# The out-projection of a Mamba-2 block takes its contraction blocks in pairs

## The diff under test

Blocks 0 to 5 and 8 to 15 are taken in pairs: TensorE waits for the operands of both blocks, and then makes the six products of a row tile in succession. Blocks 6 and 7 stay single. Each of `g_hi`, `g_lo` and the out-projection's weight parts has four buffers in place of two; those with numbers 2 and 3 lie in the memory of the chunks' buffers (`m_t`, `xdec`, `state`) and wait for the group's last chunk.

```diff
@@ buffers
-        m_t = [sb(f"m_t{s}", [P, 2, UC], F32) for s in range(2)]
-        xdec = [sb(f"xdec{s}", [P, UC], F32) for s in range(2)]
-        state = [sb(f"state{s}", [P, UC], F32) for s in range(2)]
+        with ExitStack() as chunks:
+            m_t = [chunks.enter_context(nc.sbuf_tensor(f"m_t{s}", [P, 2, UC], F32)) for s in range(2)]
+            xdec = [chunks.enter_context(nc.sbuf_tensor(f"xdec{s}", [P, UC], F32)) for s in range(2)]
+            state = [chunks.enter_context(nc.sbuf_tensor(f"state{s}", [P, UC], F32)) for s in range(2)]
+
+        g_hi += [sb(f"g_hi{s}", [P, BANK], F32R)[:, :] for s in (2, 3)]
+        g_lo += [sb(f"g_lo{s}", [P, BANK], F32R)[:, :] for s in (2, 3)]
+        o_hi = [w_hi[s][:, :] for s in range(2)] + [sb(f"o_hi{s}", [P, BANK], F32R)[:, :] for s in (2, 3)]
+        o_lo = [w_lo[s][:, :] for s in range(2)] + [sb(f"o_lo{s}", [P, BANK], F32R)[:, :] for s in (2, 3)]
...
+        BLOCKS = [[0, 1], [2, 3], [4, 5], [6], [7]] + [[k, k + 1] for k in range(G, 2 * G, 2)]
@@ split_hi (weights, ScalarE); split_lo follows with the same buffer
-                s = n % 2
+                s = n % 2 if n < 2 * UT else n % 4
-                wait(act, s_mm, JW * J + n - 1)
+                if n in (2 * UT + 2, 2 * UT + 3):
+                    act.wait_ge(s_yd, done8(J, 1, NC))
+                else:
+                    wait(act, s_mm, JW * J + n - (3 if n < 2 or n > 2 * UT + 3 else 1))
@@ product_hi (gated rows, ScalarE); product_lo follows with the same buffer
-                    wait(act, s_mm, JW * J + (2 * UT if k >= 2 else 0) + k - 1)
+                    if k < 2:
+                        wait(act, s_mm, JW * J - 2 + k)
+                    elif k < 4:
+                        act.wait_ge(s_yd, done8(J, 1, NC))
+                    else:
+                        act.wait_ge(s_mm, JW * J + 2 * UT + k - 3)
@@ out-projection, TensorE
-                    for k in range(2 * G):
-                        half, i = divmod(k, G)
-                        if k == G:
-                            pe.wait_ge(s_rv, J + 1)
-                            pe.wait_ge(s_dexp, done8(J, 1, NC))
-                        pe.wait_ge(s_glo, 16 * J + k + 1)
-                        pe.wait_ge(s_lo, JW * J + 2 * UT + k + 1)
+                    for blocks in BLOCKS:
+                        for k in blocks:
+                            if k == G:
+                                pe.wait_ge(s_rv, J + 1)
+                                pe.wait_ge(s_dexp, done8(J, 1, NC))
+                            pe.wait_ge(s_glo, 16 * J + k + 1)
+                            pe.wait_ge(s_lo, JW * J + 2 * UT + k + 1)
                         for t in range(4):
-                            if k == 0 and t == 3:
+                            if blocks[0] == 0 and t == 3:
                                 pe.wait_ge(s_y1, done8(J, 1, NC))
-                            last = out_rows(pe, banks(4 - 4 * half + t), g_hi[k % 2], g_lo[k % 2],
-                                            w_hi[k % 2], w_lo[k % 2], tok(t), i == 0, i == G - 1)
-                        last.then_inc(s_mm, 1)
-                        if k == AHEAD:
+                            for k in blocks:
+                                half, i = divmod(k, G)
+                                last = out_rows(pe, banks(4 - 4 * half + t), g_hi[k % 4], g_lo[k % 4],
+                                                o_hi[k % 4], o_lo[k % 4], tok(t), i == 0, i == G - 1)
+                                if t == 3:
+                                    last.then_inc(s_mm, 1)
+                        if AHEAD in blocks:
```

More of the change, by code:

```diff
@@ L900, in heads @@
         sq_acc = sb("sq_acc", [P, L], F32)
-        g_hi = [sb(f"g_hi{s}", [P, BANK], F32R) for s in range(2)]
-        g_lo = [sb(f"g_lo{s}", [P, BANK], F32R) for s in range(2)]
+        g_hi = [sb(f"g_hi{s}", [P, BANK], F32R)[:, :] for s in range(2)]
+        g_lo = [sb(f"g_lo{s}", [P, BANK], F32R)[:, :] for s in range(2)]
         rs = sb("rs", [P, NC], F32)
         nwt = sb("nwt", [P, 2 * UP], F32)
+        with ExitStack() as chunks:
[6 more added lines that the diff above has]
+        o_lo = [w_lo[s][:, :] for s in range(2)] + [sb(f"o_lo{s}", [P, BANK], F32R)[:, :] for s in (2, 3)]
         s_raw, s_cpar = a["hs_raw"], a["hs_cpar"]
@@ L1039, in split_hi @@
             def split_hi(act, J, n):
-                s = n % 2
+                s = n % 2 if n < 2 * UT else n % 4
                 act.wait_ge(s_raw[n % 4], 16 * (JW // 4) * J + 16 * (n // 4 + 1))
-                wait(act, s_mm, JW * J + n - 1)
+                if n in (2 * UT + 2, 2 * UT + 3):
+                    act.wait_ge(s_yd, done8(J, 1, NC))
+                else:
+                    wait(act, s_mm, JW * J + n - (3 if n < 2 or n > 2 * UT + 3 else 1))
                 if n < 2 * UT:
-                    ins = act.activation(w_hi[s][:, :], w_raw[n % 4][:, :], ACT.Copy)
+                    ins = act.activation(o_hi[s], w_raw[n % 4][:, :], ACT.Copy)
                 else:
                     i = (n - 2 * UT) % G
-                    ins = act.activation(w_hi[s][:, :], w_raw[n % 4][:, :], ACT.Copy, scale=nwt[:, i:i + 1])
+                    ins = act.activation(o_hi[s], w_raw[n % 4][:, :], ACT.Copy, scale=nwt[:, i:i + 1])
                 ins.then_inc(s_hi, 1)
             def split_lo(dve, J, n):
-                s = n % 2
+                s = n % 2 if n < 2 * UT else n % 4
                 dve.wait_ge(s_hi, JW * J + n + 1)
                 if n < 2 * UT:
-                    ins = dve.tensor_tensor(w_lo[s][:, :], w_raw[n % 4][:, :], w_hi[s][:, :].bitcast(F32),
+                    ins = dve.tensor_tensor(o_lo[s], w_raw[n % 4][:, :], o_hi[s].bitcast(F32),
                                             ALU.subtract)
@@ L1058, in split_lo @@
                     i = (n - 2 * UT) % G
-                    ins = dve.scalar_tensor_tensor(w_lo[s][:, :], w_raw[n % 4][:, :], nwt[:, i:i + 1],
-                                                   w_hi[s][:, :].bitcast(F32), ALU.mult, ALU.subtract)
+                    ins = dve.scalar_tensor_tensor(o_lo[s], w_raw[n % 4][:, :], nwt[:, i:i + 1],
+                                                   o_hi[s].bitcast(F32), ALU.mult, ALU.subtract)
                 ins.then_inc(s_lo, 1)
@@ L1169, in product_hi @@
                     half, i = divmod(k, G)
-                    wait(act, s_mm, JW * J + (2 * UT if k >= 2 else 0) + k - 1)
+                    if k < 2:
[4 more added lines that the diff above has]
+                        act.wait_ge(s_mm, JW * J + 2 * UT + k - 3)
                     act.wait_ge(s_xg, tile4(J, 0, max(i, UP - 1)) + 1)
-                    act.activation(g_hi[k % 2][:, :], hsc[:, i, half * BANK:(half + 1) * BANK], ACT.Copy)\
+                    act.activation(g_hi[k % 4], hsc[:, i, half * BANK:(half + 1) * BANK], ACT.Copy)\
                        .then_inc(s_ghi, 1)
@@ L1310, in product_lo @@
                     dve.wait_ge(s_ghi, 16 * J + k + 1)
-                    dve.tensor_tensor(g_lo[k % 2][:, :], hsc[:, i, half * BANK:(half + 1) * BANK],
-                                      g_hi[k % 2][:, :].bitcast(F32), ALU.subtract).then_inc(s_glo, 1)
+                    dve.tensor_tensor(g_lo[k % 4], hsc[:, i, half * BANK:(half + 1) * BANK],
+                                      g_hi[k % 4].bitcast(F32), ALU.subtract).then_inc(s_glo, 1)
                 def rows_ahead(J, k):
```

## The computation

```python
proj = hidden_states @ in_proj_w.T
gate, hBC, dt = jnp.split(proj, [INTER, INTER + CONV_DIM], axis=-1)
...
y = (Y_diag + Y_off).reshape(b, L, H, P) + D_res
xg = y.reshape(b, L, INTER) * jax.nn.silu(gate)
xr = xg.reshape(b, L, G, INTER // G)
xr = xr * jax.lax.rsqrt(jnp.mean(xr * xr, axis=-1, keepdims=True) + EPS)
normed = xr.reshape(b, L, INTER) * norm_weight
return normed @ out_proj_w.T          # 1024 x 8192 by 8192 x 512
```

## Where the time went without the edit

| what | value |
| --- | --- |
| median of 3 executions | 1974.6 us (1974.3 to 1975.12) |
| the profiled execution's own time | 1975.63 us |
| its span in the trace | 1973.8 us |
| TensorE matmul busy | 1890.7 us, 96% |
| VectorE busy | 1386.8 us, 70% |
| ScalarE busy | 1100.9 us, 56% |
| GpSimd busy | 514.8 us, 26% |
| out-projection products, high by high (L68) | 512, 205.2 us busy |

### Its profile

The page is one execution under the profiler, slowest core; times in us unless marked ns, Lnnn a source line. Parts: engine busy times, 40 slices in busy tenths (PEclk is TensorE's granted clock), DMA queues, the critical chain, the costliest instruction groups (busy, mean ns, idle before and its releaser), DMA issues. The chain is left out here.

```text
span 1973.8 us, 29951 instructions
## 1 busy us (share of the span) xinstructions
PE 1890.7 (96%) x10834; PEld 1532.5 (78%) x10834; DVE 1386.8 (70%) x1644; ACT 1100.9 (56%) x1368; POOL 514.8 (26%) x369
## 2 busy tenths in 40 slices
PE   6798999999999999999999999999999999989997
PEld 5687877887788778877887788778877887767886
DVE  7765778577857785779577857786779677973236
ACT  4543676467645764576467646764676467653133
POOL 1340342034203420342044204320432043300001
PEclk9998999999999999999999999999999999989999
DMA  2365534342434343434343434343434443521122
GB/s 93 97 184 160 164 102 148 118 145 100 150 119 145 99 145 123 144 100 145 121 147 100 144 119 149 100 145 119 144 101 144 123 139 100 191 81 38 48 70 80
DMA packets 121791, 240.96 MB, mean 122 GB/s; under 512 B 18560, under 2 KB 45824, under 8 KB 121664
## 3 DMA queue, kind: packets, MB, share of 16 engines
q1 hardware_dynamic: 119280, 235.27, 37.9%
q0 software_dynamic: 2384, 3.94, 0.6%
HBM read 221.33 MB, written 17.83 MB: 121 GB/s over the span
## 5 line engine op out<-in xcount | busy, mean ns | idle before, releaser
L60 PE MATMUL psum<-xT_hi,w_hi 128*128 128x512 f32 x1256 | 515.1, 410 | 26.5 <-DVE w_lo L1055 10.4
L62 PE MATMUL psum<-xT_hi,w_lo 128*128 128x512 f32 x1256 | 495.1, 394 | 0.0
L61 PE MATMUL psum<-xT_lo,w_hi 128*128 128x512 f32 x1256 | 494.4, 394 | 0.0
L1407 POOL TENSOR_TENSOR hsc<-hb,cpar 128x1024 f32<-128x1024 f32 x64 | 137.4, 2146 | 887.2 <-ACT hb L1144 887.2
L1258 DVE SCALAR_TENSOR_TENSOR hb<-psum,cpar,hb 128x1023 f32<-128x1023 f32 x189 | 242.2, 1282 | 129.1 <-ACT hb L1125 124.6
L60 PEld LDWEIGHTS psum<-xT_hi,w_hi 128*128 128x128 f32 x1256 | 238.5, 190 | 98.1 <-issue 21.8
L62 PEld LDWEIGHTS psum<-xT_hi,w_lo 128*128 128x128 f32 x1256 | 238.3, 190 | 52.8
L61 PEld LDWEIGHTS psum<-xT_lo,w_hi 128*128 128x128 f32 x1256 | 239.0, 190 | 44.8
L1227 DVE TENSOR_TENSOR m_t<-m_t,bcg 128x1024 f32<-128x1024 f32 x128 | 186.3, 1455 | 92.1 <-ACT m_t L1083 91.3
L68 PE MATMUL psum<-w_hi,g_hi 128*128 128x512 f32 x512 | 205.2, 401 | 3.7 <-DVE g_lo L1311 2.9
L1078 ACT ACTIVATE psum<-psum 128x1024 f32<-128x1024 f32 x128 | 129.5, 1012 | 131.5 <-PE psum L1453 131.5
(11 more groups left out here) (169 smaller groups left out, 3071.6 us busy)
## 6 DMA issues: line engine op xcount, KB each, us to landing
bcg<-bcg_scratch SPq DMA_DIRECT2D x128, 768.0 KB, 5.0
w_raw<-w_main SPq DMA_DIRECT2D x256, 256.0 KB, 2.7
edec<-ecs_scratch SPq DMA_DIRECT2D x224, 128.0 KB, 4.4
w_raw<-w_ffn SPq DMA_DIRECT2D x22, 256.0 KB, 2.6
w_raw<-w_down SPq DMA_DIRECT2D x22, 256.0 KB, 2.5
w_raw<-w_bcdt SPq DMA_DIRECT2D x17, 256.0 KB, 2.9
bcg_scratch<-hb SPq DMA_DIRECT2D x8, 512.0 KB, 3.4
bcg_scratch<-pb_st SPq DMA_DIRECT2D x8, 512.0 KB, 3.6
```

The lines of the kernel that those rows point to most:

```text
L60: pe.matmul(out, w_hi[:, w], x_hi[:, kc, cols], start=(kc == 0), stop=False)
L61: pe.matmul(out, w_hi[:, w], x_lo[:, kc, cols], start=False, stop=False)
L62: last = pe.matmul(out, w_lo[:, w], x_hi[:, kc, cols], start=False, stop=(kc == KC - 1))
L1407: pool.tensor_tensor(hsc[:, 4 * q + i, :], hb[i % 2][:, :], cpar[:, 4 * q + i, TAPS + 1:TAPS + 2].to_broadcast([P, L]), ALU.mult).then_inc ...
```

## Measured

Change in run time: +1.2%.

The changed kernel takes 1996.64 us (median of 4, 1995.6 to 1999.94) against 1974.45 us before (median of 4): a ratio of 1.0115, with a 95% interval of 1.0103 to 1.0128. It is slower by 22 us. The profiled execution took 1999.94 us, and its span is 1998.1 us.

The account below looks back on a forecast made before the run. TensorE was taken as the limit within the out-projection. A start 2.65 us later outweighs the old stops avoided: 2.4 us a head group, 19 us for eight, giving 1994 us, slower by 1.0%, range 1988 to 1999 us.

Parts of the forecast that it names:

- later pairs: Out-projection, blocks 2 to 5: pairs start when their last operand is ready, at 532.5 and 538.45 after a first at 526.57.
- Old stops avoided: Before blocks 2 and 4 of the out-projection: pairs avoid most of the stops, some 1.0 us a group.
- net loss of 2.4: Out-projection up to block 6: its start moves from 541.7 to 544.1, 2.4 us for each head group.
- six products in succession: Out-projection bank changes: no cost there to save, since that start too comes 0.23 us after the one before.
- The turn into the feed-forward: Ahead of the feed-forward: the weights come some 0.6 us later.
- the late start: Out-projection start: the first pair needs block 1's low weight half, so TensorE starts 2.65 us later.

## Review

### Why the forecast of a slower kernel was right, and what it left out

The forecast was slower by 1.0%, 1994 us in a range of 1988 to 1999. Measured were 1996.64 us, slower by 1.15%.

**Main cause.** Taking blocks 0 and 1 as a pair makes TensorE wait for block 1's low weight half before its first product. VectorE makes that half only after the last chunk's additions. The forecast stop was 2.65 us in each of eight groups; the trace shows 2.69. From the end of one out-projection to the next one's first product the time rose from 150.6 to 153.4 us, 2.8 us a group and 22 us in all. With single blocks in the first half, and all of the new buffers and the pairs of the second half left in, the kernel took 1971.36 us against 1975.26. With nothing but that wait added to the kernel before, it took 2002.19 us.

**The cause is wider than that one operand.** The forecast said that ScalarE and VectorE work without a gap up to block 5, and that later pairs would start only when their second member is ready. That held: the pairs 2 and 3, and 4 and 5, started 6.05 and 11.98 us after the first, where 5.93 and 11.88 were forecast. With blocks 0 and 1 single but the later pairs kept, the kernel still took 1999.68 us, because a stop of 2.98 us appeared before block 2.

**Old stops avoided: too generously put.** The forecast counted 1.0 us a group for the old stops before blocks 2 and 4 and said that the pairs would avoid most of them. Its own sum took only 0.25 us for this (2.65 less a net loss of 2.4). In the groups with a full clock the out-projection did get shorter, from 47.48 to 47.0 us. But only 0.1 of these 0.48 us are stops: what the longer distances between starts have above the usual one sums to 2.88 us before and 2.78 after. The remaining 0.38 is the pace of the products that read their moving operand from the new buffers: 96 in a group, each 0.004 us faster (see the last section). The net at the full clock is 2.8 − 0.5 = 2.3 us.

**The step that was missing: the clock.** No term of the sum had it. After the stop the granted clock was 0.51, the lower of its two levels, in six of eight groups, for 3 to 6 us. With the stop filled with products whose result is thrown away the clock stayed full in all groups, and the eight out-projections took 4.65 us less in sum. The Trainium skill, "TensorE: Matmul & The Clock Gate", Part 1, says that TensorE's default state is the throttled one and that activity releases it, and gives a start-to-start time of 426.7 ns for 512 columns at the lower clock. The traces agree: in the out-projections the clock fell only at an idle stop of 2.65 us or more, though not at every one, and never where the stop was filled; and the starts lie 0.43 us apart in these stretches.

**No gain from six products in succession.** The forecast found no cost at a change of the PSUM bank that is written, and there was none to save: the blocks of pairs in the old buffers take 2.78 to 2.79 us in the second half, where before they took 2.78 to 2.80.

**The turn into the feed-forward: wrong sign.** The forecast had weights come 0.6 us later there. From the last out-projection product to the end of the span are 213.5 us after and 214.0 before. The timelines at the turn, before and then after, show what was gained:

```profile
1759.60 0.40 PE L70 MATMUL psum<-w_hi,g_lo 128*128 128x512 f32 x1
...
1759.76 1.52 ACT L263 ACTIVATE rows_sb<-acc,shift,rstd 128x512 f32<-128x512 f32 x2 [1.27 <-DVE shift L232]
...
1760.71 1.27 PE L182 MATMUL psum<-ident,rows_sb 128*128 128x128 f32 x8 [0.71 <-ACT rows_sb L263]
```

```profile
1781.11 1.52 ACT L263 ACTIVATE rows_sb<-acc,shift,rstd 128x512 f32<-128x512 f32 x2 [1.28 <-DVE shift L232]
...
1784.38 0.39 PE L70 MATMUL psum<-o_hi,g_lo 128*128 128x512 f32 x1
...
1784.61 1.04 PE L182 MATMUL psum<-ident,rows_sb 128*128 128x128 f32 x8
```

ScalarE normalises the first rows for the feed-forward 3.3 us ahead of the last product, where before it began 0.2 us behind it, and TensorE's transposes of them follow 0.23 us after that product's start and not 1.11. Some 10 us on TensorE is 1.65 us ahead of where it was before. The same 1.65 us are in each other kernel with four buffers, and not in the kernel before with only the wait added, which has two. In the changed kernel some 1.2 us of them were lost again later, where a stretch at the lower clock lasted 6.8 us and not 3.4.

The sum for the profiled executions closes: the first out-projection started 3.7 us later, 7 × 2.8 are the stops and what lies between, 381.37 − 379.96 = 1.4 came in the out-projections and −0.5 at the end, which makes the 24.3 us between the spans within rounding. Of the 3.7 us, 2.8 are the first stop; the other 1.0 goes with a half-speed stretch of the first group's projection (200.7 to 204.1 us), ahead of any out-projection, where the kernel before has the full clock. The 1.4 are −3.2 of shorter out-projections and 4.65 of the clock.

So the main term, the late start, was right in mechanism and size. That the total came out only 2.6 us above the forecast is in part luck: two terms that it did not have, 4.65 us of the clock and some −3 us of faster products, nearly cancel.

### What to carry to other kernels

Larger units of work make a consumer wait for the last of their operands before the first use. Where the producers deliver just in time, pairs cost one whole member's making at the start, wherever the first pair lies, and further buffers don't give it back, since the producers are busy and not blocked. So begin with single blocks and pair up only when the operands are ahead. And count a stop of TensorE of nearly 3 us with what comes after it, since the clock may halve: products whose result is thrown away, put into a stop that can't be removed, won 4.65 us in the out-projections here.

### What the hardware showed that was not expected

- The lower clock after a stop comes and goes. In the one profiled execution of each kernel it came after idling 2.69 us in six of eight groups of the changed kernel, after 2.65 us in four of eight where only the wait was added to the kernel before, and after 2.98 us in seven of eight where blocks 0 and 1 were single and the later pairs stayed. In this last one TensorE had been busy with products of 512 columns up to the stop, so the small products of the scan ahead of it are not needed for it. With the stop filled it came in none.
- Products are slightly faster from the new buffers. In the kernel with single blocks in the first half, where half of the blocks lie in each kind of buffer (view of line 68: shortest, median and longest, in ns):

```profile
L68 PE MATMUL psum<-w_hi,g_hi x256: 390/393/500, 325.6 to 1752.0; 128*128 128x512 f32 x128
...
L68 PE MATMUL psum<-o_hi,g_hi x256: 387/389/502, 331.9 to 1757.4; 128*128 128x512 f32 x128
```

From start to start I get a mean of 0.232 us for the old and 0.228 us for the new ones, over all three products. Over 768 products this makes about 3 us. The eight out-projections are only 1.6 us shorter in sum than before, though, since the stop before block 4 grew from 0.48 to some 0.6 us between starts and the last out-projection took 0.5 us longer than the others. With the turn into the feed-forward, 1.7 us shorter, this makes 3.3 of the 3.4 us between the profiled spans (1970.4 and 1973.8; the medians differ by 3.9). The feed-forward's second product, which no kernel here changes, shows much the same medians, 389 ns from its own weight buffers and 394 from `w_hi`, with the same two buffers of the stationary operand for both. So it goes with the buffer of the moving operand and not with the pairing; what of the buffer does it (its place in memory, or what else is read beside it) was not tried and stays open.
